# Inverse deviation as a power on GpSimd, new orders of work, and batch 1 loaded alone, in a fused two-layer graph kernel

**Profile.** One profiled execution on the slowest core, in us unless ns is written; L12 is line 12 of the kernel. 1 busy time (PEld: TensorE's weight loads), 2 busy tenths in 40 slices (PEclk: granted clock), 3 DMA queues, 4 the chain that ended last, 5 costly groups with the idle time before them and its releaser, 6 DMA issues.

```text
span 125.2 us, 2498 instructions; the slowest of 8 cores (123.7 to 125.2 us)
## 1 busy us (share of the span) xinstructions
PE 110.7 (88%) x948; PEld 78.1 (62%) x948; DVE 91.8 (73%) x250; ACT 83.3 (67%) x181; POOL 12.8 (10%) x24
## 2 busy tenths in 40 slices
PE   6929899989999999999999999894999899999910
PEld 6915654545554556446565789774866789898800
DVE  0484999899978995899989135855889689943470
ACT  4045931660668759967689999799888976765410
POOL 6000099900010001000000000000000000000000
PEclk9999999999999999999999999999999999999999
DMA  2997794000000000000000000000000000011011
GB/s 65 130 303 158 156 246 165 2 0 5 0 0 3 5 0 0 5 3 0 0 5 0 0 0 5 0 0 0 3 0 0 0 0 8 0 42 42 5 42 52
DMA packets 2453, 4.54 MB, mean 36 GB/s; under 512 B 387, under 2 KB 1798, under 8 KB 2310
## 3 DMA queue, kind: packets, MB, share of 16 engines
q1 hardware_dynamic: 2438, 4.34, 14.0%
HBM read 3.82 MB, written 0.52 MB: 35 GB/s over the span
## 4 chain that ended last, share of the span: by engine, by line
PE 63%; DVE 15%; ACT 10%; DMA 5%; issue 3%; SPq 1%; DVEq 0%
PE bank L456 9%; PE pair L533 7%; DVE row_max L646 7%; PE pair L546 6%; PE pair L437 6%; DMA x_t<-in_x_t 5%; PE pair L412 5%; PE bank L533 3%; DVE probs_one L664 3%; PE bank L546 3%; PE pair L514 3%; ACT hid L315 2%; PE pair L578 2%; PE pair L584 2%; PE pair L496 2%
## 5 line engine op out<-in xcount | busy, mean ns | idle before, releaser
L664 DVE SCALAR_TENSOR_TENSOR probs_one<-adj_in,probs 128x1024 f32<-128x1024 int32 x16 | 19.2, 1216 | 3.0 <-ACT probs L275 3.0
L646 DVE TENSOR_REDUCE row_max<-pair 128x4 f32<-128x1024 f32 x16 | 18.9, 1219 | 2.5 <-PE pair L412 2.4
L275 ACT ACTIVATE probs<-pair 128x1024 f32<-128x1024 f32 x16 | 16.0, 1022 | 6.5 <-PE pair L442 6.5
L546 PE MATMUL pair<-w_late,hid 128*128 128x128 f32 x96 | 13.0, 281 | 0.0
L533 PE MATMUL pair<-heads_qk,w_late 128*128 128x256 f32 x48 | 12.4, 384 | 0.4 <-ACT heads_qk L294 0.4
L546 PEld LDWEIGHTS pair<-w_late,hid 128*128 128x128 f32 x96 | 11.7, 191 | 0.9
L315 ACT ACTIVATE hid<-pair,cols 128x256 f32<-128x256 f32 x24 | 9.8, 473 | 3.0 <-PE pair L533 3.0
L456 PE MATMUL bank<-probs,v_base 128*32 128x256 f32 x128 | 10.2, 388 | 0.6 <-DVE v_one L638 0.5
L412 PE MATMUL pair<-heads_qk 32*128 32x256 f32 x128 | 9.2, 399 | 0.9 <-DVE row_max L646 0.7
L456 PE MATMUL bank<-probs_one,v_one 128*16 128x256 f32 x128 | 9.9, 379 | 0.0
L734 DVE BATCH_NORM_STATS2 stat<-pair 128x6 f32<-128x128 f32 x24 | 5.9, 289 | 4.9 <-PE pair L546 3.5
(11 more groups left out here) (129 smaller groups left out, 211.8 us busy)
## 6 DMA issues: line engine op xcount, KB each, us to landing
adj_in<-in_adj_t SPq DMA_DIRECT2D x1, 1024.0 KB, 8.4
w_late<-in_w_late SPq DMA_DIRECT2D x1, 768.0 KB, 15.6
w_late<-in_w_late SPq DMA_DIRECT2D x1, 512.0 KB, 12.4
out_t<-result SPq DMA_DIRECT2D x4, 128.0 KB, 1.8
x_t<-in_x_t SPq DMA_DIRECT2D x1, 384.0 KB, 6.2
wv<-in_w_v SPq DMA_DIRECT2D x1, 256.0 KB, 9.8
bvb<-in_bv SPq DMA_DIRECT2D x2, 128.0 KB, 13.2
x_t<-in_x_t SPq DMA_DIRECT2D x1, 128.0 KB, 2.3
```

The costliest lines, as they stand in the source:

```text
L275: nc.scalar.activation(probs[:, b % 2, q, :], pair[at % 3][:].rearrange("p g i -> p (g i)"), ACT.Exp).then_inc(exp_done, 1)
L546: last = nc.tensor.matmul(X_BANK[b][:, 128 * t:128 * t + 128], hid[b][:, c, 128 * t:128 * t + 128], (w2, wf2)[f][:, c, :], start=False, st ...
L646: nc.vector.tensor_reduce(row_max[:, b % 2, c, 2 * half:2 * half + 2, :].rearrange("p g j -> p (g j)"), pair[at % 3][:].rearrange("p g (j ...
L664: nc.vector.scalar_tensor_tensor(out=heads(probs_one[:, q, :]), in0=code, scalar=1.0, in1=src, op0=ALU.is_equal, op1=ALU.mult).then_inc(ma ...
```

**Starting point.**

| What | Value |
|---|---|
| time before, median of 3 runs | 126.91 us (126.41 to 127.2) |
| profiled execution's own time | 127.05 us |
| its span, first to last instruction | 125.2 us |
| TensorE (PE) busy | 110.7 us, 88% |
| VectorE (DVE) busy | 91.8 us, 73% |
| ScalarE (ACT) busy | 83.3 us, 67% |
| GpSimd (POOL) busy | 12.8 us, 10% |
| TensorE busy from 60 to 80 us | 19.94 of 20 us |
| TensorE busy from 80 to 88 us | 5.94 of 8 us |
| ScalarE busy from 80 to 88 us | 7.88 of 8 us |
| Ln of the variances on ScalarE | 16 times, mean 290 ns |
| mean granted TensorE clock of this core | 0.998 |

**Task.**

```python
# layer 0
q, k = heads(src @ Wq + bq), heads(src @ Wk + bk)
attn = softmax(q @ k.T / sqrt(16))
out = sum(heads_out(attn * (adj == r)) @ heads(src @ Wv[r] + bv[r]) for r in range(4))
x = ln(src + out @ Wo + bo, g1, beta1)
x = ln(x + gelu(x @ W1 + b1) @ W2 + b2, g2, beta2)
# layer 1
def gat(h, W, a):
    Wh = h @ W
    e = leaky_relu(Wh @ a[:F] + (Wh @ a[F:]).T, 0.2)
    return softmax(where(adj > 0, e, -9e15), axis=1) @ Wh
h = ln(x + gat(gat(x, W1, a1), W2, a2), g_ln1, b_ln1)
return ln(h + relu(h @ w_ff1 + b_ff1) @ w_ff2 + b_ff2, g_ln2, b_ln2)
# ln(x, g, b) = (x - mean) * rsqrt(var + 1e-5) * g + b
```

**Modification.** The inverse deviation becomes an addition and a power of -0.5 on GpSimd. The last norm's centring is a step of its own ahead of the wait for the inverse deviation. The two bf16 parts of the maxima of both head parities are packed into one tile of 32 columns a group, so that one transpose a chunk and one copy of 256 columns do, and two selecting matrices `sel` pick the rows for each parity; the transposed scores are made in halves of 256 columns. Batch 1 of x_t is loaded alone, the biases are loaded later, and their split moves into VectorE's program. The orders on GpSimd, ScalarE, TensorE and VectorE are new; ScalarE goes to GELU's table three times instead of four.

```diff
-                sp.dma_start(bias_rest[:].rearrange("p n d -> p (n d)"), a["biases"]).then_inc(biases_in, 16)
-                sp.dma_start(x_t[:, 1:B, :], a["x_t"][:, N:B * N].rearrange("d (b i) -> d b i", i=N)).then_inc(
-                    x_in[1], 16)
+                sp.dma_start(x_t[:, 1, :], a["x_t"][:, N:2 * N]).then_inc(x_in[1], 16)
+                sp.dma_start(x_t[:, 2:B, :], a["x_t"][:, 2 * N:B * N].rearrange("d (b i) -> d b i", i=N)).then_inc(
+                    x_in[2], 16)
                 sp.dma_start(adj_in[:], a["adj_t"]).then_inc(adj_in_sem, 16)
                 sp.dma_start(wv[:, 0:R, :], a["w_v"].rearrange("p (r d) -> p r d", r=R)).then_inc(wv_in, 16)
                 sp.dma_start(bvb[:, 0:2, :], a["bv"][0:2].partition_broadcast(128)).then_inc(bv_in, 16)
                 sp.dma_start(w_late[:, 0:W_2], a["w_late"][:, 0:W_2]).then_inc(late_in[0], 16)
+                sp.dma_start(bias_rest[:].rearrange("p n d -> p (n d)"), a["biases"]).then_inc(biases_in, 16)
...
-                    by_head = row_max[:, p].rearrange("p c g j -> p c j g")
-                    nc.gpsimd.tensor_copy(max_parts[:, p, :, :, :, 0], by_head).then_inc(max_first, 1)
+                    nc.gpsimd.tensor_copy(max_parts[:, p, :, :, 0:2], row_max[:, p]).then_inc(max_first, 1)
                     pool.wait_ge(max_first, b + 1)
-                    nc.gpsimd.tensor_tensor(max_parts[:, p, :, :, :, 1], by_head, max_parts[:, p, :, :, :, 0],
+                    nc.gpsimd.tensor_tensor(max_parts[:, p, :, :, 2:4], row_max[:, p], max_parts[:, p, :, :, 0:2],
                                             ALU.subtract).then_inc(max_split, 1)
+
+                def inverse_std(b, n):
+                    pool.wait_ge(mean_done[n], b + 1)
+                    nc.gpsimd.tensor_scalar(inv_std[b][:], mean_var[b][:, :, 1], EPS, None,
+                                            ALU.add).then_inc(var_ready[n], 1)
+                    pool.wait_ge(var_ready[n], b + 1)
+                    nc.gpsimd.tensor_tensor(inv_std[b][:], inv_std[b][:], mhalf[:].to_broadcast([128, NC]),
+                                            ALU.pow).then_inc(std_done[n], 1)
...
+                pool.wait_ge(cols_in, 16)
+                nc.gpsimd.tensor_copy(sel[:], cols[:, COL_SEL:COL_SEL + 2].rearrange(
+                    "p (j o) -> p j o", o=1).broadcast_to([128, 2, 128])).then_inc(sel_ready, 1)
                 pool.wait_ge(pads_ready, 2)
-                value_weights(); split_max(0); spread_a(); hide(); split_max(1); split_max(2); split_max(3)
+                value_weights(); split_max(0); split_max(1); spread_a(); hide(); inverse_std(0, 0); split_max(2)
+                split_max(3); inverse_std(0, 1); inverse_std(1, 0); inverse_std(2, 0); inverse_std(1, 1)
+                inverse_std(3, 0); inverse_std(2, 1); inverse_std(3, 1); inverse_std(0, 2); inverse_std(1, 2)
+                inverse_std(2, 2); inverse_std(3, 2); inverse_std(0, 3); inverse_std(1, 3); inverse_std(2, 3)
+                inverse_std(3, 3)
...
-                    nc.scalar.copy(max_t[b][:].rearrange("p j i -> p (j i)"), max_bank(b)[:, 0:2 * N]).then_inc(maxt_ready, 1)
+                    nc.scalar.copy(max_t[b][:], max_bank(b)[:, 0:N]).then_inc(maxt_ready, 1)
...
-                def inverse_std(b, n):
-                    act.wait_ge(mean_done[n], b + 1)
-                    nc.scalar.activation(inv_std[b][:], mean_var[b][:, :, 1], ACT.Ln,
-                                         bias=eps[:, 0:1]).then_inc(var_ln[n], 1)
-                    act.wait_ge(var_ln[n], b + 1)
-                    nc.scalar.activation(inv_std[b][:], inv_std[b][:], ACT.Exp, scale=-0.5).then_inc(std_done[n], 1)
...
-                keep_qk(0); keep_qk(1); keep_qk(2); count_odd(); keep_qk(3); max_copy(0); exp_unit(0, 0)
-                exp_unit(0, 1); exp_unit(0, 2); exp_unit(0, 3); max_copy(1); inverse_denominators(0); keep_prepared()
-                exp_unit(1, 0); exp_unit(1, 1); exp_unit(1, 2); inverse_std(0, 0); exp_unit(1, 3); keep_turned(0, 0)
-                gelu_table(); hidden_act(0, 0, 0); max_copy(2); hidden_act(0, 0, 1); exp_table(); exp_unit(2, 0)
-                inverse_denominators(1); exp_unit(2, 1); inverse_std(0, 1); exp_unit(2, 2); max_copy(3)
-                exp_unit(2, 3); exp_unit(3, 0); keep_turned(0, 1); exp_unit(3, 1); inverse_denominators(2)
-                edges_in(0, 0); exp_unit(3, 2); inverse_std(1, 0); exp_unit(3, 3); exps(0, 0); keep_turned(1, 0)
-                inverse_std(2, 0); gelu_table(); hidden_act(1, 0, 0); keep_turned(2, 0); exp_table()
-                inverse_denominators(3); second_input(0); gelu_table(); hidden_act(1, 0, 1); hidden_act(2, 0, 0)
-                hidden_act(2, 0, 1); exp_table(); inverse_std(3, 0); inverse_std(1, 1); edges_in(0, 1)
-                keep_turned(3, 0); keep_turned(1, 1); inverse_std(2, 1); gelu_table(); hidden_act(3, 0, 0)
-                edges_in(1, 0); hidden_act(3, 0, 1); exp_table(); exps(0, 1); keep_turned(2, 1); inverse_std(3, 1)
-                exps(1, 0); edges_in(2, 0); keep_turned(3, 1); second_input(1); exps(2, 0); inverse_std(0, 2)
-                edges_in(3, 0); edges_in(1, 1); second_input(2); keep_turned(0, 2); exps(3, 0); hidden_act(0, 1, 0)
-                exps(1, 1); edges_in(2, 1); hidden_act(0, 1, 1); second_input(3); exps(2, 1); inverse_std(1, 2)
-                edges_in(3, 1); keep_turned(1, 2); exps(3, 1); inverse_std(2, 2); hidden_act(1, 1, 0)
-                inverse_std(0, 3); hidden_act(1, 1, 1); keep_turned(2, 2); inverse_std(3, 2); hidden_act(2, 1, 0)
-                keep_turned(3, 2); inverse_std(1, 3); hidden_act(2, 1, 1); hidden_act(3, 1, 0); hidden_act(3, 1, 1)
-                inverse_std(2, 3); inverse_std(3, 3)
+                keep_qk(0); keep_qk(1); keep_qk(2); keep_qk(3); count_odd(); max_copy(0); exp_unit(0, 0)
+                exp_unit(0, 1); exp_unit(0, 2); exp_unit(0, 3); max_copy(1); inverse_denominators(0); exp_unit(1, 0)
+                exp_unit(1, 1); keep_prepared(); exp_unit(1, 2); exp_unit(1, 3); keep_turned(0, 0); gelu_table()
+                hidden_act(0, 0, 0); max_copy(2); hidden_act(0, 0, 1); exp_table(); exp_unit(2, 0)
+                inverse_denominators(1); exp_unit(2, 1); exp_unit(2, 2); exp_unit(2, 3); max_copy(3); exp_unit(3, 0)
+                exp_unit(3, 1); keep_turned(0, 1); inverse_denominators(2); exp_unit(3, 2); edges_in(0, 0)
+                keep_turned(1, 0); exp_unit(3, 3); exps(0, 0); gelu_table(); hidden_act(1, 0, 0); hidden_act(1, 0, 1)
+                exp_table(); inverse_denominators(3); second_input(0); keep_turned(2, 0); gelu_table()
+                hidden_act(2, 0, 0); keep_turned(1, 1); hidden_act(2, 0, 1); keep_turned(3, 0); edges_in(1, 0)
+                edges_in(0, 1); hidden_act(3, 0, 0); hidden_act(3, 0, 1); exp_table(); exps(0, 1); exps(1, 0)
+                keep_turned(2, 1); second_input(1); edges_in(2, 0); keep_turned(3, 1); keep_turned(0, 2)
+                edges_in(1, 1); exps(2, 0); hidden_act(0, 1, 0); exps(1, 1); edges_in(3, 0); hidden_act(0, 1, 1)
+                second_input(2); exps(3, 0); edges_in(2, 1); second_input(3); keep_turned(1, 2); exps(2, 1)
+                edges_in(3, 1); hidden_act(1, 1, 0); exps(3, 1); hidden_act(1, 1, 1); keep_turned(2, 2)
+                hidden_act(2, 1, 0); keep_turned(3, 2); hidden_act(2, 1, 1); hidden_act(3, 1, 0); hidden_act(3, 1, 1)
...
-                    pe.wait_ge(x_in[min(b, 1)], 16)
+                    pe.wait_ge(x_in[min(b, 2)], 16)
...
-                    for j in range(2):
-                        for c in range(NC):
-                            last = nc.tensor.transpose(max_bank(b)[:, N * j + 128 * c:N * j + 128 * c + 128],
-                                                       max_parts[:, b % 2, c, j].rearrange("p g k -> p (g k)"),
-                                                       identb[:])
+                    for c in range(NC):
+                        last = nc.tensor.transpose(max_bank(b)[:, 128 * c:128 * c + 128],
+                                                   max_parts[:, b % 2, c].rearrange("p g k -> p (g k)"), identb[:])
                     last.then_inc(maxt_mm, 1)
 
                 def scores_t(b, c):
                     if c == 0:
                         pe.wait_ge(maxt_ready, b + 1)
                         if b == 0:
-                            pe.wait_ge(ones_ready, 2)
+                            pe.wait_ge(sel_ready, 1)
                     banks = banks_free("T", b, c)
-                    for g in range(4):
-                        two = slice(32 * g, 32 * g + 32)
-                        nc.tensor.matmul(banks[g], heads_qk[b][two, 2, 128 * c:128 * c + 128],
-                                         heads_qk[b][two, 0:2, :].rearrange("p j i -> p (j i)"), start=True, stop=False)
-                    for g in range(4):
-
-                        two = slice(32 * g, 32 * g + 32)
```

(120 more changed lines are left out.)

47 lines of the change are left out of this document (6 added, 41 removed).

**Estimate beforehand.** TensorE, busy 88% of the span, was taken to bound the kernel, so only its idle time, start and tail could shrink: 126.9 - 1.5 (start) - 1.5 - 0.5 (middle) - 0.5 (tail) = 122.9 us, range 120.3 to 126.3.

**After the run.** Run time went up by 7.1%.

The changed kernel takes 136.1 us (median of four executions) against 126.8 us of the kernel before (median of four). The ratio is 1.0714, with a 95% interval of 1.0637 to 1.0792. The prediction was 122.9 us, with a range of 120.3 to 126.3. The profiled execution took 135.72 us; its slowest core is core 6. One of the four executions, at 146.2 us with a low clock on one die, is left out of the ratio; the other three took 135.3 to 136.6 us.

The account below looks back on a forecast made before the run.

Parts of the forecast that it names:

- the 1.5 us: Start: with batch 1 loaded alone and the biases' load moved back, scores begin near 8.1 instead of 9.9 us; 1.5 us gained.
- VectorE and TensorE both have a full queue behind that: Start: the reason given for counting 1.5 us, that both engines have work queued behind the earlier first scores.
- The middle: Fewer small operations and table loads on ScalarE: 1.5 us for the gap between 80 and 88 us, 0.5 us for small ones.
- The gap of 1.69 us: TensorE's wait for x_t, ending between 80 and 88 us where ScalarE is the chain; 1.5 us counted for this gap.
- GpSimd's nearest operation, 0.27 us: Price taken for each new GpSimd operation; two cost about the 0.5 us of ScalarE's last pair; the power had no row.
- the tail's 0.5 us: End of the kernel: the last norm's centring, 0.61 us, runs beside the inverse deviation; 0.5 us gained.
- The forecast's way to a slower end: Power takes 1.5 us, norms wait over 1 us longer, time near 128.5 us; slower by over 1% had chance 0.07.

**Why the prediction was wrong.**

**The main cause was not in the sum: the hidden bias on GpSimd now meets the first mask on VectorE.** The hidden bias is one GpSimd step of 7.1 us, which turns the codes of all batches into the large negative terms that mask non-edges in layer 1. The new order on GpSimd puts it behind the second split of the maxima. That split waits for VectorE, so the hidden bias starts 0.03 us ahead of the first mask, which then takes 5.57 us instead of 1.22 while TensorE waits for it, 4.90 us. Moving this step back in the changed kernel brought its masks back to 1.21 us and the ratio to the kernel before from 1.071 to 1.035 (131.4 us): about half of the loss. Moving it behind the split in the old kernel, and nothing else, raised that one by 5.8%, to 134.5 us. The prediction looked at GpSimd only for the price of the two new operations of a norm; the 7.1 us step and its new place stand in none of its terms, so the collision was put at nothing without a reason.

What the two share can be read from their operands. The mask reads the codes and the probabilities, both in SBUF; the hidden bias reads SBUF too. In the kernel before the reductions of the maxima from PSUM and the additions of the values, with one operand in SBUF, ran beside it at their usual 1.21 and 0.42 us. The Trainium skill, SBUF — State Buffer, section "Who interferes with whom", says that a VectorE instruction with two SBUF inputs contends with a GpSimd instruction that reads SBUF, over a read interface that the two share, and that the order of issue decides who blocks. The trace agrees on who waits. The Trainium skill, SBUF — State Buffer, section "SBUF: two separate sides", gives the winner the shared interface for the whole instruction. The trace is shorter than that: here the mask ended at 31.41 us, 1.5 us before the end of GpSimd's row, and in the kernel before a mask begun 0.67 us before that end took its usual 1.21 us. GpSimd's spans are rough, and which of the two is off is open. That the shared interface is the mechanism fits these rows but was not tested apart from the order; that the two steps read the same codes is a rival. The collision of a mask with an addition of 128x2 elements, told below, speaks against that rival, since those two read different data.

**The start: the 1.5 us came on the slowest core and was turned into a gap.** The first scores of the slowest core began 1.7 us earlier, at 8.2 us, as forecast; in the median of the cores it was 0.8 us. But "VectorE and TensorE both have a full queue behind that" failed: TensorE's queue runs into the first values, which wait for their own biases, and GpSimd gets these no earlier than before, at 12.8 to 15.8 us depending on the core (12.4 to 15.4 before). On the slowest core TensorE idled 2.31 us, and its granted clock in the stretch behind was 0.80, with matmuls at the 1.2 GHz level (scores in 2.06 us instead of 1.15).

What the low clock costs in the end is seen on two cores of the changed kernel whose biases came at the same time, 15.75 and 15.79 us: the one that kept its clock here started the first normalization at 43.68 us, the other at 44.66 us. (Behind the collision, from 25 to 45 us, the clock was low on both for a time.) The core with the earliest start of its values, at 13.88 us, got there at 41.48 us, so the late landing itself costs as well.

With the hidden bias moved ahead, two of eight cores still had the low clock and were 3.3 us or more behind the others. Eight matmuls of constants in the gap, on top of that, brought the ratio from 1.035 to 1.019 (128.3 us), and no core of four executions was above 127.0 us, where each of the four without them had one of 129.4 us or more. The two runs are from different chips, and in the profile with the matmuls the biases happened to come in time; so that a filled gap gives 1.6% is measured, and that it does so by the clock is the likely reading and not shown. The Trainium skill, TensorE: Matmul & The Clock Gate, section "What's actually happening", describes the low level as the default that activity lifts. The runs fit this: with the matmuls in the gap the granted clock was 1.00 from 12 to 25 us on all 16 cores of the two profiles.

**The biases' split was left out of the sum.** It had stood at the start, where VectorE was idle. In its new place it lies in front of the first normalization, 3 us of operations. Moving it and its load back, with the gap filled in both kernels, was worth 1.0 us of 127; with the hidden bias ahead and no matmuls in the gap it was worth 2.6% by the ratios (1.035 to 1.009), as the long gaps were gone with it.

**The middle was mis-sized: about 0.4 us and not 2.0.** From the first normalization to the end the changed kernel is 2.0 us shorter on its slowest core, and that the forecast for the middle was 2.0 us is a coincidence. The late split of the biases holds the first normalization back while TensorE goes on, so 1.8 us of TensorE's work moved ahead of that point (82.13 less 80.32 below). The stretches from the first normalization to TensorE's last matmul, on the slowest core of the kernel before, the kernel before with the power alone, the changed kernel, and the changed kernel with the hidden bias ahead and the biases early (first the length of the stretch in us, then TensorE's busy time and matmuls):

```profile
34.13:119.33 85.20, 81.84 (x688) 59.00 (x680) 63.34 (x203) 67.69 (x156) 1.05 (x4) 1.00 0.02 5
...
33.83:119.77 85.94, 81.91 (x688) 59.04 (x680) 63.62 (x203) 61.76 (x126) 17.01 (x34) 1.00 0.01 5
...
44.66:128.10 83.44, 80.32 (x712) 59.66 (x712) 63.19 (x203) 56.18 (x120) 16.51 (x34) 1.00 0.02 5
...
33.90:118.66 84.76, 82.13 (x741) 60.99 (x740) 63.31 (x202) 58.51 (x124) 16.50 (x34) 1.00 0.01 4
```

TensorE idles 3.4, 4.0, 3.1 and 2.6 us in them. The gap of 1.69 us is gone, as forecast, but other waits have come in its place; the longest of the changed kernel are 0.81 and 0.55 us, both for tokens that VectorE normalizes. With the biases split early, so that nearly the same work lies behind the cut as before (82.13 and 81.84 us), the rest takes 90.4 us in the median of the cores, against 90.8 before: 0.4 us less. The power alone makes this stretch 0.9 us longer (91.8 us), so by difference the new orders and the fewer table loads are worth about 1.3 us there; they were not run without the power.

**The power was mis-sized.** The forecast took GpSimd's nearest operation, 0.27 us, as the price of each of the two. The addition takes 0.22 us, the power 0.71 us. With the hand-overs the inverse deviation is ready 1.10 us behind the statistics, where ScalarE gave it after 0.57 us when it was free and after 0.92 us in the median of the 16 norms. At the end the wait for it eats what the separate centring saved: from the last statistics to the last result both kernels need about 2.6 us, so the tail's 0.5 us isn't there. Put alone into the old kernel the power cost 0.8% (127.7 us). The forecast's way to a slower end, a power of 1.5 us, named the right operation but not the main cause.

By ratios, undone one after the other, the account is: 3.7% for the collision, 1.6% for the gap, 0.8% for the biases, and 1.1% that is left with all three undone. Only the first share stands by itself. The gap and the biases overlap: the biases early and no matmuls in the gap gave 1.009, and the matmuls on top of that 1.011, which is no change within the intervals. The matmuls have a price too: on the chip of these runs the median span of all cores was 123.8 us for the kernel before, 123.9 us for the changed one with the hidden bias ahead and the biases early, and 124.6 us with the matmuls added. So a typical core of the best variant is level with the kernel before: its first normalization starts at 33.5 us, 33.4 before, and the start's gain doesn't reach it. On cores whose values come in time TensorE now waits 0.87 us for ScalarE's count of the codes, which the new order of TensorE needs earlier; whether this is all of it is open. The 0.9% that the best variant is slower lies in its slowest cores (125.0 us on average against 124.3), and no run shows why.

**What to carry to other kernels.**

When an order changes, follow every long operation on the slow engines, not only those that the change is about: check which VectorE operation with two SBUF operands it will now stand beside, and read both starts from the trace. A load that is made to land earlier helps only up to the next load that the queue runs into; on TensorE the gap that it opens can take the whole gain back, and it shows on some cores only, of which the slowest is the metric. When two traces are cut at a step, compare how much of the busiest engine's work lies behind the cut before a shorter rest is called faster. Price a new operation by a row of the same operation, or give the range room for it.

**What the runs showed of the hardware.**

- The collision goes both ways. The addition of 128x2 elements on GpSimd takes 0.22 us, but 1.10 us in the two of 16 cases where it started 0.17 us behind a mask on VectorE. One of them, from the timeline of the changed kernel:

```profile
62.40 1.19 DVE L668 SCALAR_TENSOR_TENSOR probs_one<-adj_in,probs 128x1024 f32<-128x1024 int32 x1
62.57 1.10 POOL L220 TENSOR_SCALAR inv_std<-mean_var 128x2 f32<-128x2 f32 x1 [5.95 <-DVE mean_var L742]
63.75 0.73 POOL L223 TENSOR_TENSOR inv_std<-inv_std,mhalf 128x2 f32<-128x2 f32 x1
```

- A power on GpSimd costs 0.71 us for 2 elements a partition, three times the addition.
- Equal gaps don't always bring the lower clock. In the changed kernel core 5 waited 2.56 us in front of the first values, and they still took 1.13 us and the scores behind them 1.15 us; core 6 waited 2.31 us, and its clock fell behind it. With the hidden bias moved ahead, waits of 1.91 and 2.03 us at this place came with the lower clock, and one of 1.85 us did not; in the old kernel with the hidden bias moved behind, a wait of 1.69 us did. In the kernel before a wait of 2.25 us left the clock at 1.00. A gap is a risk, taken anew by each core in each execution. The row of core 5:

```profile
16.67 1.13 PE L390 MATMUL bank<-wv,x_t 128*128 128x256 f32 x4 [2.56 <-POOL bvb L230]
```
